# The last stage of a two-layer graph network: blocks of nodes in order, finished group by group

### What is the reference?

```python
x = layernorm(x + L0(x, edge_index, edge_attr_16, ...))      # layer one, gives x1
# layer two, on x1:
summed = segment_sum(x1[src], dst, num_segments=n)
cnt = segment_sum(ones_like(dst), dst, num_segments=n)
neigh_mean = summed / maximum(cnt, 1.0)[:, None]
h = concatenate([x1, neigh_mean], axis=1)
x = layernorm(x1 + relu(h @ W + b))
```

### Which lines change?

Blocks of the last stage are now 128 nodes in order, so the products read nei_win in contiguous columns, and a block can be finished once its own groups are in. The pieces become seven: blocks 17 to 24 after the third group, then 0-1, 2-4, 5-7, 8-9, 10-12, and 13-16 after the last. From the fifth group on, a piece's products stand at source block 8 inside the next group's 25 matmuls. VectorE does a piece's result after the following group's sums; a piece's result of one group earlier therefore precedes the last one. The transposes of x1p stand inside groups one to four; ScalarE's copy of them puts the columns in node order. The own-weight products follow the fourth group, and their first part is 64 columns wide: the second half is an identity, which brings x1 in the new order. Four small VectorE instructions in the prologue build that half. The write of a piece has rows of 128 bytes in place of runs of 7 or 9 rows per partition.

```diff
-LN2 = [(0, 9), (9, 18), (18, 25)]
+LN2 = [...]   # (17,25), (0,2), (2,5), (5,8), (8,10), (10,13), (13,17)
+FIRST_OUT = KEPT - 1
...
-            sp.dma_start(out.rearrange("(p j) f -> p j f", j=NB)[:, j0:j1, :], y[0:FULLX, j0:j1, :]).then_inc(s_out, 16)
+            full = min(j1, N // P)
+            sp.dma_start(out[j0 * P:full * P, :].rearrange("(j p) f -> p j f", p=P), y[:, j0:full, :]).then_inc(s_out, 16)
...
-            nc.scalar.activation(x1T[:, q % 2, 0:nj * P], bank[6 + q % 2][:, 0:256].bitcast(bf16)[0:XP, 0:nj * P], ACT.Copy).then_inc(s_x1Tc, 1)
+            nc.scalar.activation(x1T[:, :].rearrange("f (p j) -> f j p", j=NB)[:, j0:j0 + nj, :],
+                                 bank[6 + q % 2][:, 0:256].bitcast(bf16)[0:XP, 0:nj * P].rearrange("f (j p) -> f j p", j=nj), ACT.Copy).then_inc(s_x1Tc, 1)
...
-        mark(v.tensor_copy(Wself_parts[:, 0, :], Wself[:, :]))
+        mark(v.memset(Wself_parts[:, 0, F:2 * F], 0.0))
+        mark(v.tensor_copy(Wself_parts[:, 0, 0:F], Wself[:, :]))
+        for t in range(PARTS):
+            mark(v.tensor_copy(Wself_parts[t * F:(t + 1) * F, 0, F:2 * F], ident[t * F:(t + 1) * F, t * F:(t + 1) * F]))
...
+        for n in range(GROUPS):          # VectorE
+            add_sums(n)
+            if n == FIRST_OUT + 1:
+                ...                      # the flag
+            if n > FIRST_OUT:
+                result(n - 1 - FIRST_OUT)
+        result(len(LN2) - 1)
...
+        TURN_AT = {(0, 0): [0, 1], (1, 0): [2], (1, 12): [3], (2, 0): [4], (2, 12): [5], (3, 0): [6]}
             for j in range(NB):          # TensorE, inside neighbours(n)
+                for q in TURN_AT.get((n, j), ()):
+                    turn_x1(q)
+                if n > FIRST_OUT + 1 and j == 8:
+                    products(n - 1 - FIRST_OUT)
                 last = nc.tensor.matmul(bank[n % 2][:, 0:A_WIDE[g]], x1p[:, j, :], A_in[r][:, j, 0:A_WIDE[g]], start=j == 0, stop=j == NB - 1)
...
+        def products(n):
+            a, c = LN2[n]
+            pe.wait_ge(s_neic, FIRST_OUT + n + 1)
+            if n < 2:
+                pe.wait_ge(s_y0, NC)
+            else:
+                pe.wait_ge(s_y, n - 1)
+            for j in range(a, c):
+                at = (j - a) * SW
+                last = nc.tensor.matmul(bank[4 + n % 2][:, at:at + SW], nei_win[0:XP, SHIFT + j * P:SHIFT + (j + 1) * P], Wnei[:, :], start=True, stop=True)
+            last.then_inc(s_np, 1)
         for n in range(GROUPS):
             neighbours(n)
-            if n == OWN_AT:
+            if n == FIRST_OUT + 1:
                 ...                      # own(q) for every q, the sum of the checks
+                products(0)
+        products(len(LN2) - 1)
```

More of the change, by code:

```diff
@@ L93, with blocks_after @@
 LN1 = [(0, 12), (12, 20), (20, 25)]
-LN2 = [(0, 9), (9, 18), (18, 25)]
+def blocks_after(n):
+    ready = []
+    for b in range(NB):
+        need = {(c // HOME) // UNITS for node in (b * P, min(N, b * P + P) - 1) for c in (node + SHIFT, max(0, node + SHIFT - P + HOME))}
+        need = set(range(min(need), min(GROUPS - 1, max(need)) + 1))
+        if max(A_ORDER.index(g) for g in need) == n:
+            ready.append(b)
+    return ready
+LN2 = []
+for _n in range(GROUPS):
+    _ready = blocks_after(_n)
+    if _n >= KEPT - 1:
+        _ready = [b for o in range(_n + 1) for b in blocks_after(o) if _n == KEPT - 1 or o == _n]
+        assert sorted(_ready) == list(range(min(_ready), max(_ready) + 1))
+        LN2.append((min(_ready), max(_ready) + 1))
+FIRST_OUT = KEPT - 1
+assert len(LN2) == GROUPS - FIRST_OUT and sum(c - a for a, c in LN2) == NB
 def fills_for(m):
@@ L107, in by_places @@
     ALU, ACT, AX = mybir.AluOpType, mybir.ActivationFunctionType, mybir.AxisListType.X
-    always, first_phase, second_phase, third_phase = ExitStack(), ExitStack(), ExitStack(), ExitStack()
+    always, first_phase, second_phase, third_phase, fourth_phase = ExitStack(), ExitStack(), ExitStack(), ExitStack(), ExitStack()
     place_list = nc.dram_tensor("place_list", (NCH * P,), u32).ap()
@@ L139, in by_places @@
     Wself = sb("Wself", [XP, F])
-    Wself_parts = sb("Wself_parts", [XP, PARTS, F], bf16)
+    Wself_parts = sb("Wself_parts", [XP, PARTS, 2 * F], bf16)
     Wnei = sb("Wnei", [XP, SW])
@@ L235, in by_places @@
     x1p = sb("x1p", [P, NB, XW], bf16)
+    own_x1 = sb("own_x1", [P, NB, 2 * F])
+    nei_win = sb("nei_win", [P, MW])
+    phase[0] = fourth_phase
     hT = sb("hT", [HW, 2, 512])
     uT = sb("uT", [HW, 2, 512])
-    x1T = sb("x1T", [XP, 2, 512], bf16)
-    nei_win = sb("nei_win", [P, MW])
-    x1W = xn
+    fourth_phase.close()
+    phase[0] = third_phase
+    x1T = sb("x1T", [XP, NP], bf16)
     third_phase.close()
@@ L528, in sync_program @@
             sp.wait_ge(s_y, n + 1)
-            sp.dma_start(out.rearrange("(p j) f -> p j f", j=NB)[:, j0:j1, :], y[0:FULLX, j0:j1, :]).then_inc(s_out, 16)
-        sp.wait_ge(s_out, 16 * len(LN2))
+            full = min(j1, N // P)
+            sp.dma_start(out[j0 * P:full * P, :].rearrange("(j p) f -> p j f", p=P), y[:, j0:full, :]).then_inc(s_out, 16)
+            if full < j1:
+                sp.dma_start(out[full * P:N, :], y[0:N - full * P, full, :]).then_inc(s_out, 16)
+        sp.wait_ge(s_out, 16 * (len(LN2) + 1))
         return done
@@ L708, in copy_x1T @@
             act.wait_ge(s_x1T, q + 1)
-            if q >= 2:
-                act.wait_ge(s_x1W, q - 1)
-            nc.scalar.activation(x1T[:, q % 2, 0:nj * P], bank[6 + q % 2][:, 0:256].bitcast(bf16)[0:XP, 0:nj * P], ACT.Copy).then_inc(s_x1Tc, 1)
+            nc.scalar.activation(x1T[:, :].rearrange("f (p j) -> f j p", j=NB)[:, j0:j0 + nj, :],
+                                 bank[6 + q % 2][:, 0:256].bitcast(bf16)[0:XP, 0:nj * P].rearrange("f (j p) -> f j p", j=nj), ACT.Copy).then_inc(s_x1Tc, 1)
         for q in range(NC):
             copy_x1T(q)
-            if q:
-                copy_x1W(act, q - 1)
-        copy_x1W(act, NC - 1)
+        for q in range(NC):
+            copy_x1W(act, q)
         for n, (a, c) in enumerate(LN2):
@@ L725, in copy_x1W @@
         act.wait_ge(s_x1W, q + 1)
-        nc.scalar.activation(x1W[:, j0:j0 + nj, :], bank[2 + q % 2][:, 0:nj * F].rearrange("p (j f) -> p j f", j=nj), ACT.Copy).then_inc(s_x1Wc, 1)
+        nc.scalar.activation(own_x1[:, j0:j0 + nj, :], bank[2 + q % 2][:, 0:nj * 2 * F].rearrange("p (j f) -> p j f", j=nj), ACT.Copy).then_inc(s_x1Wc, 1)
     def norm_by_act(act, n, a, c):
@@ L900, in vector_program @@
         dve.wait_ge(s_tab3, NTAB)
-        mark(v.tensor_copy(Wself_parts[:, 0, :], Wself[:, :]))
+        mark(v.memset(Wself_parts[:, 0, F:2 * F], 0.0))
+        mark(v.tensor_copy(Wself_parts[:, 0, 0:F], Wself[:, :]))
         link(v.tensor_scalar(number[:, P:2 * P], number[:, 0:P], float(P), None, ALU.add))
-        mark(v.tensor_tensor(rest, Wself[:, :], Wself_parts[:, 0, :], ALU.subtract))
+        for t in range(PARTS):
+            mark(v.tensor_copy(Wself_parts[t * F:(t + 1) * F, 0, F:2 * F], ident[t * F:(t + 1) * F, t * F:(t + 1) * F]))
+        mark(v.tensor_tensor(rest, Wself[:, :], Wself_parts[:, 0, 0:F], ALU.subtract))
         link(v.tensor_scalar(number[:, 2 * P:4 * P], number[:, 0:2 * P], float(2 * P), None, ALU.add))
-        mark(v.tensor_copy(Wself_parts[:, 1, :], rest))
+        mark(v.tensor_copy(Wself_parts[:, 1, 0:F], rest))
         link(v.tensor_scalar(number[:, 4 * P:8 * P], number[:, 0:4 * P], float(4 * P), None, ALU.add))
-        v.tensor_tensor(Wself_parts[:, 2, :], rest, Wself_parts[:, 1, :], ALU.subtract).then_inc(s_ws, 1)
+        v.tensor_tensor(Wself_parts[:, 2, 0:F], rest, Wself_parts[:, 1, 0:F], ALU.subtract).then_inc(s_ws, 1)
         link(v.tensor_scalar(number[:, 8 * P:16 * P], number[:, 0:8 * P], float(8 * P), None, ALU.add))
@@ L1082, in vector_program, with add_sums, result @@
         v.tensor_scalar(checks[HID:HW, 4:5], stat[HID:HW, 0, 1:2], float(E), None, ALU.not_equal).then_inc(s_checks, 1)
-        for n, g in enumerate(A_ORDER):
+        def add_sums(n):
+            g = A_ORDER[n]
             dve.wait_ge(s_nei, n + 1)
+            if n:
+                dve.wait_ge(s_neic, n)
             made = bank[n % 2]
             spans = [(SUPERS[s][0] * HOME, A_AT[s], a_width(s)) for s in SUPERS_OF[g]]
-            for to, first, w in spans:
+            for to, first, w in spans[:-1]:
                 dve.wait_ge(s_chain, chain[0])
                 mark(v.tensor_tensor(nei_win[:, to:to + w], nei_win[:, to:to + w], made[:, first:first + w], ALU.add))
+            to, first, w = spans[-1]
             dve.wait_ge(s_chain, chain[0])
[L1091 to L1100, removed]
+            v.tensor_tensor(nei_win[:, to:to + w], nei_win[:, to:to + w], made[:, first:first + w], ALU.add).then_inc(s_neic, 1)
+        def result(n):
+            a, c = LN2[n]
             m = len(LN1) + n
+            if n == 0:
+                dve.wait_ge(s_x1Wc, NC)
             dve.wait_ge(s_np, n + 1)
```

(34 more changed lines are left out.)

### What did one profiled run look like?

The page is one execution under the profiler, slowest core; times in us unless marked ns, Lnnn a source line. Parts: engine busy times, 40 slices in busy tenths (PEclk is TensorE's granted clock), DMA queues, the critical chain, the costliest instruction groups (busy, mean ns, idle before and its releaser), DMA issues.

```text
span 1228.5 us, 44646 instructions
## 1 busy us (share of the span) xinstructions
PE 1027.4 (84%) x18475; PEld 966.7 (79%) x18475; DVE 886.5 (72%) x3233; ACT 683.0 (56%) x1259; POOL 783.1 (64%) x817
## 2 busy tenths in 40 slices
PE   4685627999978987798779679999899999988896
PEld 3573517999978987798779679999899999986555
DVE  8678877888866866675678657878888887775614
ACT  2530005777756665575566556776777777774110
POOL 2777777777777777777777777777777777100000
PEclk9655658999989988999889889999999999997596
DMA  5461103222213220331032122132121102104180
GB/s 199 155 247 25 30 18 85 58 79 67 66 36 86 62 60 19 87 81 42 16 99 73 38 53 76 50 82 56 39 46 30 40 22 45 24 10 183 66 245 16
DMA packets 129226, 86.26 MB, mean 70 GB/s; under 512 B 57108, under 2 KB 126203, under 8 KB 128632
## 3 DMA queue, kind: packets, MB, share of 16 engines
q1 hardware_dynamic: 101916, 69.51, 19.2%
q0 software_dynamic: 25792, 13.26, 4.8%
q10 hardware_dynamic: 1308, 0.55, 0.2%
HBM read 39.42 MB, written 43.82 MB: 68 GB/s over the span
## 4 chain that ended last, share of the span: by engine, by line
POOL 42%; PE 29%; issue 16%; DVE 9%; ACT 3%; ACTq 1%; DMA 1%; SPq 0%; POOLq 0%; DVEq 0%
POOL placed L556 42%; PE bank L1256 5%; PE bank L1252 5%; PE bank L1254 5%; PE bank L1351 3%; PE bank L1233 3%; PE bank L1281 3%; PE bank L1287 2%; DVE hot L960 2%; PE bank L1265 1%; DVE hid L973 1%; ACT hid L657 1%; PE bank L1335 1%; PE bank L1326 1%; PE bank L1239 1%
## 5 line engine op out<-in xcount | busy, mean ns | idle before, releaser
L556 POOL DMA_INDIRECT placed<-rows,places x797 | 770.6, 967 | 259.6 <-issue 242.4
L960 DVE TENSOR_SCALAR hot<-number,tile 128x128 bf16<-128x128 uint16 x1800 | 341.9, 270 | 30.5 <-DMA tile<-placed 30.5
L1252 PE MATMUL bank<-V,hotT 128*128 128x128 bf16 x2700 | 304.0, 223 | 0.0
L1254 PE MATMUL bank<-U,hotT 128*128 128x128 bf16 x2700 | 303.2, 222 | 0.0
L1256 PE MATMUL bank<-Cw,rowT 128*128 128x128 bf16 x2700 | 302.7, 222 | 0.0
L968 DVE SCALAR_TENSOR_TENSOR bank<-bank,hid 128x512 f32<-128x512 f32 (+2 forms) x229 | 158.6, 692 | 164.2 <-ACT hid L657 158.0
L647 ACT ACTIVATE hotT<-bank 128x1024 bf16<-128x1024 bf16 (+2 forms) x229 | 230.0, 1004 | 43.2 <-PE bank L1233 42.1
L663 ACT ACTIVATE hid<-bank 128x512 bf16<-128x512 f32 (+2 forms) x229 | 135.0, 590 | 183.8 <-DVE bank L968 179.3
L657 ACT ACTIVATE hid<-bank 128x512 bf16<-128x512 f32 (+2 forms) x229 | 136.2, 595 | 110.9 <-PE bank L1256 106.4
L1252 PEld LDWEIGHTS bank<-V,hotT 128*128 128x128 bf16 x2700 | 194.1, 100 | 0.3
L1281 PE MATMUL bank<-hid,hot 128*128 128x64 bf16 (+1 forms) x2700 | 120.8, 195 | 87.1 <-DVE hid L973 74.6
(11 more groups left out here) (210 smaller groups left out, 992.0 us busy)
## 6 DMA issues: line engine op xcount, KB each, us to landing
blocks_out<-A SPq DMA_DIRECT2D x30, 490.0 KB
A<-blocks_out SPq DMA_DIRECT2D x6, 2450.0 KB, 14.8
placed<-fill SPq DMA_DIRECT2D x9, 1600.0 KB, 10.7
tile<-placed SPq DMA_DIRECT2D x222, 64.0 KB
placed<-rows,places POOLq DMA_INDIRECT x797
ea_in<-in_edge_attr_dram SPq DMA_DIRECT2D x19, 184.0 KB
ea_in<-in_edge_attr_dram SPq DMA_DIRECT2D x11, 176.0 KB
ea_in<-in_edge_attr_dram SPq DMA_DIRECT2D x3, 192.0 KB
```

Source lines behind the costliest of these rows:

```text
L556: pool.indirect_dma_start(out=placed, in_=rows[:, m % RR, c, :], in_offset=None, out_offset=bass.IndirectOffsetOnAxis(ap=index, axis=0)).t ...
L960: ins = v.tensor_scalar(hot[:, k % RH, side, c, :], number[:, at:at + P], who, None, ALU.is_equal)
L1252: nc.tensor.matmul(to, hotT[:, k % 2, c * P:(c + 1) * P], V[:, j, t, :], start=c == 0 and t == 0, stop=False)
L1254: nc.tensor.matmul(to, hotT[:, k % 2, (n + c) * P:(n + c + 1) * P], U[:, i, t, :], start=False, stop=False)
```

### How fast was the old version?

| what | value |
|---|---|
| median of 3 runs | 1230.7 us (1230.63 to 1234.41) |
| profiled execution | 1230.43 us, its span 1228.5 us |
| mean granted TensorE clock | 0.887 of full |
| busy, share of the span | PE 84%, DVE 72%, POOL 64%, ACT 56% |
| 1158.0 to 1187.0 us: PE busy, granted clock | 29.00 us, 0.92 |
| 1187.0 to 1201.6 us: PE busy, granted clock | 13.77 us, 1.00 |
| 1201.6 to 1210.3 us: PE busy, granted clock | 7.87 us, 0.82 |
| 1210.3 to 1228.5 us: PE busy, granted clock | 7.47 us, 0.50 |

### What happened to the run time?

Change in run time: -0.52%.

The changed kernel took 1225.45 us (median of 9 runs, 1219.88 to 1227.83), the kernel before 1230.64 us (9 runs, 1229.68 to 1234.41). The ratio, which is not exactly that of the two medians, is 0.9948, with a 95% interval of 0.9935 to 0.9961: a gain of 4.8 to 8.0 us. The profiled execution took 1226.81 us, its span 1225.0 us.

The account below looks back on a forecast made before the run. TensorE's nearly gapless count products were taken to bound the kernel until VectorE's last sum, with a serial end behind. Terms: -12.0 + 5.3 - 0.7 + 0.3 + 1.0 = -6.1 us, or 1224.6 us; range 1220.5 to 1229, 8 times in 10.

Parts of the forecast that it names:

- The end: From VectorE's last sum to the last result: 19.3 us shrink to 7.3 us, so 12.0 us are removed.
- The 21 small products: Float32 products moved ahead of the last sum: 0.25 us each near full clock, adding 5.3 us of TensorE time.
- Transposes and own-weight products: Between the sixth and seventh group they took 5.2 us with waits on ScalarE; spread out, 0.7 us less.
- Count products unchanged: TensorE's count products in the last stage: the sum gave them no term; they double only if the clock halves.
- the way to the other side: Float32 products or their VectorE waits halve TensorE's clock for half the last five groups: about 1236 us; chance of slower 0.10.
- No new wait of TensorE on VectorE: Last stage: VectorE's work per group, 0.6 + 3.3 us, fits into a group's 4.6 us.
- The prologue: Small added instructions at the kernel's beginning may add 0.3 us.
- the write in rows of 128 bytes: Writing results at the kernel's end in rows of 128 bytes may add 1 us.

### Why the forecast of 1224.6 us held, and which of its terms did not

The kernel became 5.2 us faster (1230.64 to 1225.45 us), and the forecast was 6.1 us faster. The cause of the gain is that all but two results are finished while TensorE is still at the count products: from VectorE's last sum to the last result there were 19.3 us before and are 7.2 after, and that more than pays for the 7.4 us that the added work puts ahead of the last sum. With the new order of blocks but all products and results left behind the last sum, the end was 16.9 us and the kernel took 1228.1 us.

With the overlap left out, then, about half of the gain was gone; the order and the contiguous columns bring the rest. In the kernel before, contiguous columns alone shortened the stage by 2.4 us, but its median of 1230.4 us can't be told from 1231.0.

- **The end, -12.0 us forecast, -12.2 measured.** The step was: one small sum and then results of 3 and 4 blocks, 3.2 and 3.5 us. They end 7.18 us after the start of the last sum. This was read from a result of 7 blocks (4.35 us) and holds because the instructions shorten less than their blocks.
- **The 21 small products, +5.3 us forecast, +6.4 measured.** This step was wrong in its reading, and two errors made up for each other. A float32 product leaves two records in the profile, so 18 records in 4.51 us were 9 products of 0.50 us and not 18 of 0.25. The forecast itself divided 12.1 us by 25 products, with 50 records in the row, and had 0.48 us where it priced the half clock; but the products before took that at either clock. Nor was the clock near full: it was at half from about 1207 us, 1.4 us into those 4.51. At 0.50 us the term would have been +10.5 us and the forecast about 1230 us, almost no gain. What saved it is luck, as no term had it: the products now read contiguous columns, and at full clock the weight load takes 192 ns in place of 335. With this alone changed in the kernel before, the 9 products took 2.21 us, 0.25 us each. Inside a group, at full clock, a product costs 0.59 / 3 = 0.20 us in the changed kernel. Against that, 10 of the 21 fell into a stretch at half clock and cost 3.53 + 0.69 us.
- **Transposes and own-weight products, -0.7 us forecast, -0.2 measured.** The stretch to the fourth group's sum is 1.65 us longer, by the transposes, and the gap between groups fell from 5.17 to 3.30 us. Spreading the transposes removed most of the waits, but the burst that was left still waits for ScalarE three times.
- **Count products unchanged: this step was wrong.** The sum had no term for them. The forecast named a fall of the clock as the way to the other side, and gave it half of the last five groups. It came, for 6.9 us behind the burst. Eight count products took 2.61 us in place of 8 x 0.166 = 1.33. With the ten slow small products (4.22 us, where they took 2.27 without the fall) it costs 1.3 + 1.9 = 3.2 us. Its cause was named wrongly, though: not the float32 products between the others, but the burst of own-weight products. With that burst put inside the fourth group the clock stayed at 1.00, the row of 8 products took 1.90 us and the stretch to the last sum went from 54.1 to 49.3 us (1223.4 us in all; of the 4.8 us, 3.2 are clock and most of the rest the waits in the burst). With the burst kept and the float32 products taken apart, or left to the end, the clock fell all the same, and in the second case before the burst's last products were through.
- **No new wait of TensorE on VectorE: right.** From 1192.2 to 1213.8 us TensorE is busy for 21.60 of 21.60 us; VectorE waits 0.8 to 1.5 us for each group.
- **The prologue, +0.3 us, and the write in rows of 128 bytes, +1 us: neither is seen.** From the last result to the end of the span there are 4.0 us, against 4.2 before. The stage began 1.5 us later, but its starts in six profiles differ by 4 us, and the prologue's part can't be told from that.

The sum ahead of the last sum is then +1.65 - 1.87 + 6.36 + 1.28 = +7.4 us, as measured, and with -12.2 and -0.2 for the end the stage is 5.0 us shorter. That the total held is in part luck: the misses of 1.1 us at the small products, 0.5 at the own-weight products and 1.3 at the count products stand against the 1.3 us of prologue and write that did not show.

On the clock, the Trainium skill, page "TensorE: Matmul & The Clock Gate", part 1, says that the gate goes by how busy TensorE has been recently. The traces agree: the clock fell behind a stretch busy for 2.56 of 3.30 us and did not where the same products stood in a stretch busy for 4.90 of 4.90 us. In the kernel before, though, 4.37 of 5.20 us left it at 1.00. No run here shows whether the waits or the narrow products count.

### What carries over to other kernels?

When an end of serial results can be cut by blocks, let each block be finished as soon as its inputs are in, and count the price at the engine that sets the pace: here 12 us of the end cost 7 us ahead of it. A burst of narrow products with waits between them is better put inside dense work: here the half clock behind it cost about as much (3.2 us) as the burst itself (3.3 us). And before a duration is divided by a count of records, see how many records one operation leaves, and which clock they ran at.

### What was not expected of the hardware?

- A float32 weight load of 128 columns at a stride of 25 elements took 314 to 338 ns at a granted clock of 1.00 and of 0.50 alike; contiguous it took 192 ns at full clock and 333 at half (medians). The Trainium skill, page "Advanced Engine Details and Errata", section "SBUF Cachelines", says that full rate needs at least two accesses to the same line of 16 bytes. Two kernels that differ in nothing else agree: 9 products took 4.51 us strided and 2.21 us contiguous. At half clock the loads show no such difference (333 against 336 ns), and where the penalty begins was not tried.
- ScalarE's copy (the lines below, before and changed) of a transposed chunk into every 25th bfloat16 column took a median of 2501 ns, and 597 ns into contiguous ones. It is hidden here behind three groups of count products: ScalarE is busy for 16.02 us from 1160 to 1182 us, and the last copy ends at 1178.7 us, 3.4 us ahead of the burst that needs it.

```profile
L711 ACT ACTIVATE x1T<-bank x7: 270/597/600, 1187.4 to 1191.6; 97x512 bf16<-97x512 bf16 x6, 97x128 bf16<-97x128 bf16 x1
```

```profile
L737 ACT ACTIVATE x1T<-bank x7: 752/2501/2837, 1161.8 to 1178.0; 97x512 bf16<-97x512 bf16 x6, 97x128 bf16<-97x128 bf16 x1
```

- Behind the same burst the clock stayed at half for 3.3 us with only count products following, 6.9 us with a row of float32 products, and 10.3 us with float32 products and count products in turn.
- In the kernel before, a gap of 5.2 us with transposes and own-weight products in turn (busy for 4.37 of 5.20 us) left the clock at 1.00. Why that one did not bring the clock down wasn't tried.
